# A two-pass graph layer kernel: more of its products split into three, parts made further ahead, two ring sizes changed

**Profiler page.** One profiled execution on the slowest core, in us unless ns is written; L12 is line 12 of the kernel. 1 busy time (PEld: TensorE's weight loads), 2 busy tenths in 40 slices (PEclk: granted clock), 3 DMA queues, 4 the chain that ended last, 5 costly groups with the idle time before them and its releaser, 6 DMA issues.

```text
span 1697.3 us, 17205 instructions
## 1 busy us (share of the span) xinstructions
PE 1644.8 (97%) x5312; PEld 984.3 (58%) x5312; DVE 1237.4 (73%) x1085; ACT 301.9 (18%) x401; POOL 575.6 (34%) x922
## 2 busy tenths in 40 slices
PE   5889999999999999999999999999999999999996
PEld 2335545655666676677767787887544444444442
DVE  4587669676779678787878888889867856675761
ACT  0000001111221232232323333343000000000000
POOL 2031341241340403223140414137215545654363
PEclk9989999999999999999999999999999999999998
DMA  9999999999998937887877768669999999999950
GB/s 271 332 338 301 298 274 266 273 249 261 247 241 226 244 98 211 220 222 205 210 219 213 210 179 224 183 184 236 337 337 348 332 349 339 309 342 311 294 161 12
DMA packets 475947, 428.84 MB, mean 253 GB/s; under 512 B 54288, under 2 KB 472976, under 8 KB 475856
## 3 DMA queue, kind: packets, MB, share of 16 engines
q1 hardware_dynamic: 235584, 207.98, 44.7%
q10 hardware_dynamic: 235440, 207.92, 43.8%
q0 software_dynamic: 4832, 11.84, 2.2%
HBM read 419.40 MB, written 8.13 MB: 252 GB/s over the span
## 4 chain that ended last, share of the span: by engine, by line
PE 89%; ACTq 5%; DVE 2%; DMA 1%; issue 1%; POOL 1%; ACT 1%; POOLq 0%
PE sums L359 87%; ACTq L333 4%; PE fin L413 2%; DVE a_lo L496 1%; ACTq L339 1%; DMA in_z_hi<-adj 1%; DMA a_full<-adj 1%; ACT a_hi L430 0%; DVE a_full L491 0%; DVE in_x_hi L491 0%; POOL sq L293 0%; ACT part L444 0%; DMA y_out<-y 0%; POOL y_out L643 0%; ACT agg L440 0%
## 5 line engine op out<-in xcount | busy, mean ns | idle before, releaser
L491 DVE STREAM_TRANSPOSE a_full<-a_full 128x1024 f32<-128x1024 f32 (+1 forms) x464 | 556.1, 1221 | 104.7 <-DMA a_full<-adj 104.5
L359 PE MATMUL sums<-a_full,x_full 128*128 128x512 f32 x1024 | 449.5, 596 | 26.4 <-DVE a_full L491 26.4
L359 PEld LDWEIGHTS sums<-a_full,x_full 128*128 128x128 f32 x1024 | 195.3, 191 | 265.8 <-issue 257.3
L496 DVE TENSOR_TENSOR a_lo<-a_full,a_hi 128x1024 fp32r<-128x1024 f32 x206 | 274.1, 1331 | 102.3 <-ACT a_hi L430 102.1
L430 ACT ACTIVATE a_hi<-a_full 128x1024 fp32r<-128x1024 f32 x206 | 214.1, 1058 | 465.3 <-PE sums L359 319.2
L599 POOL DMA_DIRECT2D partial<-part x15 | 9.9, 658 | 602.7 <-ACT part L444 602.7
L359 PE MATMUL sums<-a_hi,x_lo 128*128 128x512 f32 x480 | 200.0, 417 | 0.0
L359 PE MATMUL sums<-a_hi,x_hi 128*128 128x512 f32 x480 | 190.2, 396 | 0.0
L359 PE MATMUL sums<-a_hi,z_hi 128*128 128x512 f32 x480 | 188.9, 394 | 0.0
L359 PE MATMUL sums<-a_hi,z_lo 128*128 128x512 f32 x480 | 187.4, 390 | 0.0
L359 PE MATMUL sums<-in_z_lo,x_full 128*128 128x512 f32 x400 | 176.8, 592 | 0.9 <-DVE in_z_lo L491 0.9
(11 more groups left out here) (85 smaller groups left out, 1282.0 us busy)
## 6 DMA issues: line engine op xcount, KB each, us to landing
a_full<-adj SPq DMA_DIRECT2D x920, 128.0 KB, 5.5
a_full<-adj ACTq DMA_DIRECT2D x920, 128.0 KB, 6.3
in_z_hi<-adj SPq DMA_DIRECT2D x216, 128.0 KB, 7.0
in_z_hi<-adj ACTq DMA_DIRECT2D x216, 128.0 KB, 7.8
in_z_lo<-adj SPq DMA_DIRECT2D x216, 128.0 KB, 7.1
in_z_lo<-adj ACTq DMA_DIRECT2D x216, 128.0 KB, 7.7
in_x_hi<-adj SPq DMA_DIRECT2D x184, 128.0 KB, 7.5
in_x_hi<-adj ACTq DMA_DIRECT2D x184, 128.0 KB, 8.1
```

What stands on the lines that cost most here:

```text
L359: return nc.tensor.matmul(dst, left, right, start=start, stop=False, skip_group_check=True)
L491: nc.vector.transpose(chunk, chunk).then_inc(turned, 1)
L496: nc.vector.tensor_tensor(pair_of(room(unit.group, low=True), unit), pair_of(room(unit.group), unit), high_of(pair).bitcast(F32), ALU.subtract
```

**Starting point.**

| what | value |
| --- | --- |
| time, median of 3 runs | 1698.11 us (1697.98 to 1698.39) |
| the profiled execution's own time | 1699.11 us |
| its span | 1697.3 us |
| PE busy (TensorE matmul) | 1644.8 us, 97% |
| DVE busy (VectorE) | 1237.4 us, 73% |
| ACT busy (ScalarE) | 301.9 us, 18% |
| POOL busy (GpSimd) | 575.6 us, 34% |
| HBM read | 419.40 MB |
| chain that ended last | PE 89%, ACTq 5%, DVE 2% |

**Task.**

```python
s = sigmoid(w)[:, None]
z = layernorm(x + s * relu((adj @ x) @ W_agg) + (1 - s) * x)        # first layer
out = relu((adj / adj.sum(1, keepdims=True)) @ (z @ weight)) + 1e-4
y = layernorm(z + out)                                               # second layer
```

**Change tried.** A single product (a unit that serves only one layer) can now be split too: three matmuls, with low and high parts of the left and of the right operand (`x` parts in the first pass, `z` parts in the second). This holds for 136 units of the second pass and 110 units (55 pairs) of the first. The pairs' high parts get more rooms in rows 1 to 14 (5 or 6 in place of 3), and high and low parts are made further ahead. GpSimd splits the `x` columns that this needs two rows ahead of time. The second pass's ring has 7 buffers in place of 9, that of rows 0 to 8 has 5 in place of 6. The gate weights `w` are loaded in rows and transposed by VectorE. `adj` loads are issued ahead of the `x` loads of the same group. The last row's norm runs on VectorE alone, with an inverse root by integer start and three steps, and its store goes out on two queues.

```diff
+def split_second(c, t):
+    return c > NB // 2 and c % 2 == 1 and (t < 2 or c == NB - 1)
+def split_to(r, c):
+    return 0 if c % 2 == 0 or r < HALF_FROM else UT // 2 if r < ALL_FROM else UT   # 3, 12
...
-        self.split = self.both
+        self.split = self.both or (split_second(c, t) if group.second else t < split_to(group.r, c))
...
+    def hi_slots(g):
+        if g.second or g.r > NB - 2:
+            return [0, 1, 2]
+        if g.r <= UPPER_TO:
+            return [0, 1, 2, 3, 4]
+        return [0, 1, 2, 4, 5, 6] if g.r <= 12 else [0, 1, 2, 5, 6]
...
+        hi_ahead, lo_ahead = HI_AHEAD, LO_AHEAD                               # 5, 4
+        big_ring = len(hi_slots(group))
+        if group.second:
+            hi_ahead, lo_ahead = HI_AHEAD + ALONE_AHEAD, LO_AHEAD + ALONE_AHEAD   # 9, 8
+        elif big_ring > NHI:
+            hi_ahead, lo_ahead = big_ring + 3, big_ring + 1
+            if group.r > UPPER_TO:
+                hi_ahead = min(hi_ahead, u - group.first + HI_AHEAD + 1)
+                lo_ahead = min(lo_ahead, u - group.first + LO_AHEAD + 1)
...
-    upper = [0, 1, 2, 6, 7, 8]
-    in_order = [3, 4, 5] + [(n_first + k) % NBUF for k in range(NBUF)] + [6, 7, 8]
+    upper = [0, 1, 2, 7, 8]
+    in_order = [3, 4, 5, 0, 1, 2, 6]
...
-            k = in_order[(g.n - n_first) % NALL]
+            k = in_order[(g.n - n_first) % NSECOND]                           # 9 -> 7
...
             for g in groups:
+                load_half(sp, g, 0)
                 if g.n < NB // 2:
                     load_x(sp, g, 0)
-                load_half(sp, g, 0)
...
+                if not unit.both and not g.second and t % 2 == 0:
+                    pe.wait_ge(x_split, n_ahead[c, t])
...
-                    pool.dma_start(w_in[q * Q:(q + 1) * Q, 4 * S:4 * S + 4], w_rows[S, q],
-                                   allow_slow_non_contiguous=True).then_inc(w_loaded, 16)
+                    pool.dma_start(w_turn[at:at + Q // 2, half:half + Q], w_rows[S, q]
+                                   ).then_inc(w_loaded, 16)
...
             for j in range(NB - 1):
+                for c, a, b, last in ahead.get(j, []):
+                    pool.wait_ge(mul_done, last + 1)
+                    split_x(c, a, b)
+                    pool.sem_inc(x_split, 1)
                 row_block0(j)
...
-            add_relu1(nc.vector, step, jobs[-1][1])
-            norm(nc.vector, step, y[:, :, :], root_by_pool).then_inc(last_y, 1)
+            for t in range(UT):
+                step(nc.vector.bn_stats(stats[:, t, :], v[:, t, :]))
...
+            store_last(act, 1)
```

More of the change, by code:

```diff
@@ L7 @@
 F32R = mybir.dt.float32r
+I32 = mybir.dt.int32
 AX = mybir.AxisListType
@@ L21 @@
 NALL = 9
+NSECOND = 7
 UPPER_TO = NB // 2
@@ L24 @@
 NHI = 3
+NROOM = 7
 TURN_AHEAD = 12
@@ L28 @@
 LO_AHEAD = 4
+ALONE_AHEAD = 4
 SUM_AT = 3
@@ L32 @@
 TAIL = 16
+HALF_FROM, ALL_FROM = 3, 12
 LN_EPS = 1e-5
 OUT_EPS = 1e-4
+ROOT_START = 1597463007.0
 class Group:
@@ L110, in build @@
     split_at = {u: k for k, u in enumerate(split)}
+    def hi_slots(g):
[4 more added lines that the diff above has]
+        return [0, 1, 2, 4, 5, 6] if g.r <= 12 else [0, 1, 2, 5, 6]
+    hi_place, hi_free, free = [], [], [0] * NROOM
+    for u in split:
+        if units[u].group.r == UPPER_TO + 1:
+            free[5:] = [max(free[k], first_unit[UPPER_TO + 1]) for k in (5, 6)]
+        k = min(hi_slots(units[u].group), key=lambda k: free[k])
+        hi_place.append(k)
+        hi_free.append(free[k])
+        free[k] = u + 2
@@ new lines, in build @@
+    hi_at, lo_at = {}, {}
+    for u in split:
+        group = units[u].group
+        hi_ahead, lo_ahead = HI_AHEAD, LO_AHEAD
[7 more added lines that the diff above has]
+                lo_ahead = min(lo_ahead, u - group.first + LO_AHEAD + 1)
+        hi_at.setdefault(u - hi_ahead, []).append(units[u])
+        lo_at.setdefault(u - lo_ahead, []).append(units[u])
@@ L112, in build @@
     last_use = {unit.c: unit.u for unit in units if unit.group.job == NB - 1}
     z_order = sorted(range(NB - 1), key=lambda c: last_use[c])
+    ahead = {}
+    for r in (HALF_FROM, ALL_FROM):
+        done = {unit.c: unit.u for unit in units if unit.group.job == r - 1}
+        ahead[r - 1] = [(c, split_to(r - 1, c), split_to(r, c), done[c])
+                        for c in sorted(done, key=lambda c: done[c]) if c > r - 1 and c % 2]
+    n_ahead, count = {}, 0
+    for r in sorted(ahead):
+        for c, a, b, _ in ahead[r]:
+            count += 1
+            for t in range(a, b):
+                n_ahead[c, t] = count
@@ L118, in build @@
     n_first = sum(not g.second for g in groups)
-    upper = [0, 1, 2, 6, 7, 8]
-    in_order = [3, 4, 5] + [(n_first + k) % NBUF for k in range(NBUF)] + [6, 7, 8]
+    upper = [0, 1, 2, 7, 8]
+    rest = None
+    in_order = [3, 4, 5, 0, 1, 2, 6]
     place, before, landed, held = [], [], [], {}
     for g in groups:
+        if g.n == n_first:
+            in_order[3:6] = sorted(range(NBUF), key=lambda k: held[k][-1].n)
         if g.second:
-            k = in_order[(g.n - n_first) % NALL]
+            k = in_order[(g.n - n_first) % NSECOND]
@@ L125, in build @@
         else:
-            k = upper[g.n % len(upper)] if g.r <= UPPER_TO else g.n % NBUF
+            there = upper if g.r <= UPPER_TO else upper[:NBUF]
+            k = min(there, key=lambda k: held[k][-1].n if k in held else -1)
         before.append(held[k][-1] if k in held else None)
@@ L164, in build @@
     out_rows = out.rearrange("(S q b t i) d -> S b q i t d", q=4, b=4, t=UT, i=Q)
-    w_rows = w.rearrange("(S q b t i) -> S q i b t", q=4, b=4, t=UT, i=Q)
+    w_rows = w.rearrange("(S q b t i) -> S q (b t) i", q=4, b=4, t=UT, i=Q)
     with ExitStack() as ctx:
@@ L195, in build @@
         w1_row = sb("w1_row", [P, D])
+        w_turn = sb("w_turn", [P, NB * UT])
         w_in = sb("w_in", [P, NB, UT])
@@ L210, in build @@
         var = sb("var", [P, UT])
+        stats = sb("stats", [P, UT, 6])
+        moments = sb("moments", [P, UT, 2])
+        last_rstd = sb("last_rstd", [P, 3, UT])
         rstd = sb("rstd", [P, UT])
@@ L222, in build @@
         w_loaded = sem("w_loaded")
+        w_turned = sem("w_turned")
         weights_loaded = sem("weights_loaded")
@@ L238, in build @@
         z_ready = sem("z_ready")
+        x_split = sem("x_split")
         y_stored = sem("y_stored")
         pool_step = sem("pool_step")
-        pool_through = sem("pool_through")
         dve_step = sem("dve_step")
-        last_var = sem("last_var")
-        last_rstd = sem("last_rstd")
+        last_whole = sem("last_whole")
         last_y = sem("last_y")
@@ L270, in pair_of, with high_room @@
             return rows[:, :, unit.at * Q:(unit.at + 2) * Q].rearrange("p s (t k) -> p t s k", t=2)
+        def high_room(pair):
+            k = hi_place[pair]
+            if k < NHI:
+                return a_hi[:, k]
+            here = (x_hi[:, 8:11:2], x_hi[:, 12:15:2], z_hi[:, 14:16], z_lo[:, 14:16])[k - NHI]
+            return here.rearrange("p c t d -> p c (t d)")
         def high_of(pair):
-            return a_hi[:, pair % NHI].rearrange("p t (s k) -> p t s k", s=STRIPS)
+            return high_room(pair).rearrange("p t (s k) -> p t s k", s=STRIPS)
         def acc(j):
@@ L286, in row_sum @@
         def row_sum(g, step, dst, src):
-            if g is nc.vector:
-                return step(g.tensor_reduce(dst, src[:, :, :], AX.X, ALU.add))
             half = D // 2
@@ L323, in load_half @@
                 queue.wait_ge(mul_done, max(last_use[c] for c in range(*taken_over(g))) + 1)
-                if k % 3:
+                if k > NBUF:
                     queue.wait_ge(z_ready, min(taken_over(g)[1], NB - 1))
@@ L340, in load_x, with store_last @@
                                     ).then_inc(x_loaded[c], 16)
+        last_out = agg.rearrange("p k (t d) -> p k t d", t=UT)[:, NJ % 2]
+        def store_last(queue, half):
+            r = jobs[-1][1]
+            queue.wait_ge(last_y, 1)
+            for q in (2 * half, 2 * half + 1):
+                queue.dma_start(out_rows[r // 4, r % 4, q], last_out[q * Q:(q + 1) * Q]
+                                ).then_inc(last_stored, 16)
         block = ctx.enter_context(nc.Block())
@@ L346, in _ @@
             for g in groups:
+                load_half(sp, g, 0)
                 if g.n < NB // 2:
                     load_x(sp, g, 0)
-                load_half(sp, g, 0)
[L350 to L353, removed]
+            store_last(sp, 0)
             sp.wait_ge(last_stored, 64)
@@ L383, in multiply @@
                 pair = split_at[u - t % 2]
-                hi = a_hi[:, pair % NHI, t % 2, :]
+                hi = high_room(pair)[:, t % 2, :]
                 lo = unit_of(room(g, low=True), unit)
@@ L427, in high @@
                 act.wait_ge(turned, UT * (unit.group.n + 1))
-                if pair >= NHI:
-                    act.wait_ge(mul_done, split[pair - NHI] + 2)
```

(101 more changed lines are left out.)

**Estimate beforehand.** TensorE was taken to bound the kernel almost everywhere. From 1698 us, 39 came off for pace, 4 were added back for waits and 4 came off for start and last store: near 1659 us, range 1647 to 1677.

**Effect.** The kernel now needs 2.6% less time.

The changed kernel takes 1654.34 us (median of four runs, 1654.16 to 1655.28) against 1698.05 us: ratio 0.9744, 95% interval 0.9727 to 0.9761. 43.7 us are gone. The profiled execution took 1654.16 us, its span is 1652.4 us; PE is busy for 1605.0 us, DVE for 1373.2 (before 1237.4), ACT for 416.5 (before 301.9).

The account below looks back on a forecast made before the run.

Parts of the forecast that it names:

- Pace: TensorE, both passes: a split single product takes 0.158 us less; 21.5 us over 136 units, 17.4 over 110, together 39 us.
- the forecast's price: A single product split into three takes 0.70 us on TensorE against 0.858, 0.158 us less per unit.
- VectorE tight but not in the way: Second pass: 68 added subtractions, 90 us over some 460, take VectorE from 31.5 to 40 of 43 us.
- The shorter ring: Second pass, strongest counter-case: late high parts, TensorE waits 0.6 us in each of 72 groups, 1702 us; slower: 0.07.
- 4 us taken off for waits: Deduction from the gain, 4 us, for waits brought by VectorE's added subtractions.
- 3 us for the start: Start, where loads bound: cheaper gate-weight load and earlier first block may give 3 us, an estimate.
- 1 us for the last store: End of the kernel: the last store on two queues gives about 1 us, an estimate.

**Why the prediction was right, and which sizes were off.**

The prediction was 1659 us with a range of 1647 to 1677; measured were 1654.3. The main cause is the one it named: TensorE was busy for 97% of the span before and after, a product split into three takes 0.70 us in place of 0.858, and 246 units do so. With all these units put back the kernel took 1681.4 us; its rows 3 to 14 were 16.1 us longer and its second pass 22.0 us, together 38.1, against a forecast of 38.2 for the 242 units there. 27 of the 43.7 us remain as the splits' net worth, because they also cost something in two places: row 15 is 7.2 us longer with them, and the end 5.0.

- **Pace, 21.5 us for the second pass and 17.4 for the first: right.** With the second pass alone unsplit that pass took 472.7 us in place of 450.8; with the first pass alone unsplit, rows 3 to 14 took 15.5 us more for 106 of its 110 units (16.7 by the forecast's price).
- **VectorE tight but not in the way, 40 of 43 us (93%) busy in the second pass: right, and somewhat too high.** It was busy for 84 to 89 of 100 us there, and TensorE waited for no part of a product in the whole pass. The shorter ring cost nothing that shows: with no single product split, the pass took 472.8 us with 7 buffers as with 9 before.
- **4 us taken off for waits that a tight VectorE brings: near in size by luck, wrong in place and cause.** Row 15 lost 6.7 us. Its own four split units come right before the second pass, when ScalarE issues two groups of loads (5.4 and 6.0 us), and their high parts stand behind these; after the longest wait, 3.26 us, TensorE's granted clock was also at 0.50 for a few us. With only those four units full again the kernel took 1651.1 us: they cost 3.2 us net.
- **3 us for the start: too little, 9.7 by the trace** (8 to 11, by the scatter of four profiles with the same start). Loads bound the first rows, and in 10 to 20 us their rate rose from 221 to 308 GB/s. With the old load of the gate weights alone the rate was 225 GB/s again, row 2's dense layer began 3.1 us later and the time was 1656.7 us. The rest is not tried alone; the order of the loads is the likely part, since with the old load the first product still came at 15.8 us in place of 19.0 before the change.
- **1 us for the last store: wrong in kind.** With the second pass unsplit the end takes 11.5 us after the last dense layer, 5 us less than in the kernel before. There the shorter norm and the store on two queues brought the output home 1.6 us sooner after that layer (11.2 in place of 12.7), and GpSimd was done early, so that its closing drain of 8.7 us no longer came last. In the changed kernel the end takes 16.4 us, as in the kernel before: the program waits for that drain, and GpSimd's last row is late by VectorE's fuller list. Freeing the norm of GpSimd alone gave nothing (1654.4 us).
- **The longer lead was not priced:** without any single split, rows 3 to 14 were 3.7 us shorter than before. Lead, rings and order of the loads changed together there, and no run parts them.

The sum came out some 5 us high. In the traces (where the whole gain is 44.9 us, 5.9 over the forecast 39) the start gave 6.7 us more than forecast and the unpriced 3.7 us came on top, while row 15 took 2.7 us more than the 4 taken off, and pace and end together gave 1.8 us less.

**What to carry to other kernels.**

Where one engine is busy all the time at a steady distance between starts, price a change by that distance times the count, and look for its cost in the lists of the other engines where several duties fall together: at a change of stage, and at the end. A small operation that a later stage waits for (here a reciprocal of 0.17 us) is delayed by all that stands before it in its engine's list: in this kernel by 4.8 us in place of 1.1. Read what closes the program: the engine that ends last need not be the one that makes the output.

**What the runs showed of the hardware.**

GpSimd's closing drain lasted 8.5 to 8.7 us in seven of the eight profiles (7.4 us with the gate weights' old load). In the kernel before, GpSimd's part in the last norm, an inverse root of 1 us at 1688.6 us, put this drain at 1688.5 to 1697.0 us, so that the program ended 3.5 us after SyncE's arrival at 1693.5.

After TensorE had waited 3.26 us for a high part, its granted clock was 0.50 (1.2 GHz) from 1174 to 1176 us, and products that start 0.23 us apart at 1.00 started 0.43 us apart.

With a load of 8,192 scattered 4-byte values under way, the loads together reached 225 GB/s from 10 to 20 us at a DMA share of 1.28, against 308 GB/s at 1.15 with the same values loaded in rows of 128 B. The Trainium skill's page "DMA: Bandwidth & Descriptors", section Specifications, asks for transfers of at least 512 B for full rate. The windows agree that the 4-byte load is dear; the rows of 128 B are below that figure too, and no run here tests where the limit lies.

GpSimd's small sums took 381 ns in the mean after the change and 331 before, with VectorE busy for 83% in place of 73% of the span; one addition took 2.16 us beside VectorE's subtractions and 1.27 us with VectorE idle. The Trainium skill's page "SBUF — State Buffer", section "SBUF: two separate sides", names a port pair that these two engines lock for whole instructions; the longer times agree with it, and no run here isolates it.
